# In place keys for the latent products, waits tile by tile, and an end collected in pairs

## The chip, the cores and the metric

The program runs on one core of a Trainium2 chip. The core has five engines with a queue of instructions each: TensorE (PE in the profile, its weight loads PEld), VectorE (DVE), ScalarE (ACT), GpSimd (POOL) and SyncE (SP), which here only issues transfers. They meet at semaphores alone. The metric is the device time of the whole program in microseconds (us), less is better, as the median of three runs.

## The reference, cut to what matters

The program is a decoder of two layers over x of 4 sequences of 512 tokens, width 512. Each layer has a self attention, a cross attention to a context of 64 rows, and a feed-forward part; after each of the six the sum with x is normalised. Only the last two parts are touched:

```python
# cross attention of layer 1, 16 heads, keys of 64 rows per sequence
attn = softmax(scores)                                     # b h s l
ctx_c = jnp.einsum('bhsl,bld->bhsd', attn, kv_r)           # kv_r: 64 x 128 per sequence
ctx_lat = jnp.einsum('bhsd,hkd->bhsk', ctx_c, w_kc_kv)
ctx = ctx_lat.transpose(0, 2, 1, 3).reshape(Bv, Sv, H * K)
return ctx @ Wo.T
# experts of layer 1: two of 8 experts per token
out = jnp.zeros_like(hs).at[token_slots].add(out_rows * scores_sorted[:, None])
# and after each
x = _layernorm(x + part)
```

## The kernel before, in words

The 2048 tokens are 16 tiles of 128 rows; four tiles are a batch (one sequence). resid holds x for all 16 tiles. Every product with fp32 accuracy is three fp16 matmuls (mm3, lines 119 to 121): high by high, high by low and low by high parts.

The end of the cross attention (tensor_e, scalar_e, vector_e) reorders the algebra. For each head the kernel first makes em = w_kc_kv by Wo (product, lines 1901 to 1904). Then, for each of the four batches b, it makes the latent products z = kv_r[b] by em, eight pairs of heads (lines 1927 to 1936), six matmuls of 64 columns of weights for a pair. The weights are the batch's rows of the keys: kb_hi and kb_lo, one buffer each, into which ScalarE (line 2035) and VectorE (line 2179) copy the batch's slice of kvr_hi and kvr_lo before the batch. z goes to a ring of four PSUM banks; ScalarE takes the high part (ez_hi, line 2039), VectorE the low part (ez_lo, line 2182), and the low part frees the bank (the wait in line 1930). ScalarE begins with a batch when the last output of the batch before is made (line 2036), since ez_hi is written over. After the eight pairs come the outputs: four tiles, eight mm3 each, attention weights (ept) by ez (lines 1940 to 1948). VectorE adds each tile to resid (line 2197) and takes its statistics. Between the tiles stand pieces of the next part: turning rows for the router (tensor_rows, L2426), the router's logits (tensor_logits, L2439), ranks and lists. In VectorE's queue a batch is: kb_lo, the eight ez_lo, pieces of the router, four tiles of add and statistics.

The experts' part (tensor_f and so on) runs 46 steps of 128 gathered rows. Each step's outcome is scattered to ybuf in HBM by GpSimd (line 2676). At the end the second half of the tokens, tiles 8 to 15, is collected: when all scatters have landed, SyncE loads f_back from ybuf, for a batch of four tiles the first expert's rows and then the second's (back, line 2364). For each tile ScalarE scales the first (first, line 2596), GpSimd adds it to resid (add, line 2679), VectorE adds the second, scaled (total, line 2837) and takes statistics (lines 140 to 143). When the four tiles of a batch are ready ScalarE takes the deviations (line 2605), VectorE inverts them and makes the shift (shift, lines 2849 and 2850), ScalarE normalises tile by tile (final, line 2610), and SyncE stores the batch (store, line 2376).

Of the kernel before, what the change touches and what calls it, by code (L numbers as in the profile page):

```python
# [7 lines left out]
ALU = mybir.AluOpType  # L8
# [3 lines left out]
P = 128  # L12
B, S, D = 4, 512, 512
KC = D // P
ST = S // P
# [49 lines left out]
def build(nc, io):  # L65
# [11 lines left out]
    with ctx:  # L77
# [1605 lines left out]
        kb_hi = at("kb_hi", 97.5, [LK], F16)  # L1683
        kb_lo = at("kb_lo", 97.75, [LK], F16)
# [126 lines left out]
        def tensor_e(pe):  # L1811
# [112 lines left out]
            for b in range(B):  # L1924
                pe.wait_ge(e_kbhi, b + 2)
                pe.wait_ge(e_kblo, b + 2)
                for hp in range(PAIRS):
                    n = PAIRS * b + hp
                    if n >= 4:
                        pe.wait_ge(e_zlo, n - 3)  # L1930
                    for w, x, start, stop in ((kb_hi, em_hi, True, False), (kb_hi, em_lo, False, False),
                                              (kb_lo, em_hi, False, True)):
                        for a in range(2):
                            last = nc.tensor.matmul(banks[64 * a:64 * a + 64, Z_BANKS[hp % 4], :], w[:, :], x[:, 2 * hp + a, :],
                                                    start=start, stop=stop)
                    last.then_inc(e_z, 1)
                if b >= 2:
                    tensor_logits(pe, ST * (b - 1) - 1)
                pe.wait_ge(e_zlo, PAIRS * (b + 1))
                for t in range(ST):  # L1940
                    n = ST * b + t
                    if n >= 2:
                        pe.wait_ge(e_added, ST + n - 1)
                    for hp in range(PAIRS):
                        x = bass.ts(t, P)
                        last = mm3(pe, banks[:, Z_OUT[t % 2], :], ept[:, b, 0, hp, x], ept[:, b, 1, hp, x], ez_hi[:, hp, :],
                                   ez_lo[:, hp, :], hp == 0, hp == PAIRS - 1)
                    last.then_inc(e_out, 1)
                    if 1 <= b <= 2:
                        tensor_rows(pe, ST * (b - 1) + t)  # L1950
                        if t:
                            tensor_logits(pe, ST * (b - 1) + t - 1)
                    if b == 3 and t == 0:
                        tensor_ranks(pe, 0)
                    if b == 3 and t == 2:
                        tensor_inverse(pe, 0)

        def scalar_e(act):
# [75 lines left out]
            for b in range(B):  # L2034
                nc.scalar.copy(kb_hi[:, :], kvr_hi[:, b, :]).then_inc(e_kbhi, 1)
# [46 lines left out]
        def vector_e(vec, step):  # L2082
# [95 lines left out]
            def batch(b):  # L2178
                nc.vector.tensor_scalar(kb_lo[:, :], kvr_lo[:, b, :], 1.0, None, ALU.mult).then_inc(e_kblo, 1)
# [134 lines left out]
        y_second = [Again(e_in[0].sem, 16 * 12), Again(e_in[1].sem, 16 * 12), Again(d_stack[0], 12 * 16 * 2 * B), Again(d_stack[1], 12 * 16 * 2 * B)]  # L2314
# [38 lines left out]
        def sync_f(sp):  # L2353
# [15 lines left out]

            def scattered(tiles):  # L2370
                for i in range(3):
                    sp.wait_ge(y_out[i], 16 * len(range(i, tiles, 3)))
# [38 lines left out]
            back(2)  # L2411
            back(3)
            store(2)
            store(3)
            sp.wait_ge(stored, 16 * B)
# [154 lines left out]
        def scalar_f(act):  # L2570
# [25 lines left out]
            def first(tile):  # L2596
                b = tile // ST
                act.wait_ge(g_take.sem, g_take.past(b // 2 + 1))
                act.wait_ge(y_in[b], 16)
# [48 lines left out]
            for b in range(2, B):  # L2648
                deviations(b)
                for tile in range(ST * b, ST * (b + 1)):  # L2650
                    final(tile)
# [148 lines left out]
        def vector_f(vec, step):  # L2800
# [36 lines left out]
            def total(tile):  # L2837
                b = tile // ST
                vec.wait_ge(g_second.sem, g_second.past(tile + 1))
                vec.wait_ge(y_second[b].sem, y_second[b].past(16))  # L2840
# [32 lines left out]
            for b in range(2, B):  # L2873
                for tile in range(ST * b, ST * (b + 1)):
                    total(tile)
                if b == B - 1:
                    shift(2)
            shift(3)

# [194 lines left out]
```

## Time and profile before

| | us |
|---|---|
| median of 3 runs (2155.83 to 2156.37) | 2155.91 |
| time of the profiled execution | 2152.35 |
| its span in the trace | 2150.6 |
| PE busy | 1877.8 (87%) |
| DVE busy | 1463.8 (68%) |
| ACT busy | 812.8 (38%) |
| POOL busy | 627.3 (29%) |

The span is what the records cover, from the first to the last; the profiled execution's own time is 1.75 us above it. Matmuls are pipelined: a matmul of 512 columns is shown with 0.38 us, and the next begins 0.22 us later. The mean clock granted to TensorE over the span was 0.959 of full speed.

### The profile page before, as it was taken

The page shows a single profiled execution, that of the slowest core. Times are in us where ns is not written, and L with a number is a line of the kernel's source. Part 1 is how long each engine was busy: PE and PEld are TensorE (multiplying, and loading weights), DVE is VectorE, ACT ScalarE, POOL GpSimd, SP SyncE. Part 2 cuts the span into 40 slices and gives each one's busy share as a digit, 9 for nine tenths or more (in the row PEclk, how much of TensorE's full clock was granted, in tenths as well). Part 3 has the DMA queues.
Part 4 walks back from the last instruction along what each step waited for, and adds up shares of the span by engine and source line. Part 5 has one row for each costly group of instructions (what it writes and reads, how often), then busy time and mean ns, then how long its engine had stood idle before and what let it go on. Part 6 is the DMA issues. An engine that isn't in the chain of part 4 may idle for free.

```text
span 2150.6 us, 31748 instructions
## 1 busy us (share of the span) xinstructions
PE 1877.8 (87%) x11190; PEld 940.1 (44%) x11190; DVE 1463.8 (68%) x2387; ACT 812.8 (38%) x1249; POOL 627.3 (29%) x434
## 2 busy tenths in 40 slices
PE   7999576659989999689998899999999978999991
PEld 3444343334434444355555444444444434455550
DVE  5567776677885343567575699999999965634453
ACT  3334335452222332355454332222222243254463
POOL 2200000007997002233131033333333301144552
PEclk9999898979999999999999999999999989999996
DMA  7322001212443000020001000000000032333344
GB/s 286 118 78 78 6 8 71 78 64 76 152 172 118 1 1 3 22 70 18 21 18 32 27 19 25 19 24 20 23 24 18 24 111 84 144 117 107 129 148 148
DMA packets 52722, 145.26 MB, mean 68 GB/s; under 512 B 8826, under 2 KB 15738, under 8 KB 48384
## 3 DMA queue, kind: packets, MB, share of 16 engines
q1 hardware_dynamic: 45248, 123.26, 16.6%
q0 software_dynamic: 7360, 20.46, 3.0%
q8 instruction: 74, 1.21, 0.2%
q14 instruction: 40, 0.33, 0.1%
HBM read 108.03 MB, written 33.03 MB: 66 GB/s over the span
## 4 chain that ended last, share of the span: by engine, by line
PE 50%; issue 23%; DVE 14%; POOL 6%; ACT 5%; DMA 1%; POOLq 0%; DVEq 0%; ACTq 0%; SPq 0%
PE banks L119 9%; PE banks L120 9%; PE banks L121 9%; POOL e_p L1773 6%; PE banks L951 4%; PE banks L949 4%; PE banks L1409 3%; PE banks L961 2%; PE banks L963 2%; DVE resid L151 2%; DVE d_nmax L1564 1%; PE banks L1306 1%; DVE ch_lo L1039 1%; DVE bn_raw L140 1%; PE banks L1375 1%
## 5 line engine op out<-in xcount | busy, mean ns | idle before, releaser
L1773 POOL TENSOR_TENSOR e_p<-e_p,e_t 128x512 f32<-128x512 f32 x128 | 161.5, 1273 | 326.9 <-DVE e_t L2098 326.3
L949 PE MATMUL banks<-xT_hi,wc 128*128 128x512 f16 x512 | 195.1, 381 | 2.9 <-DVE c_hid L1034 1.9
L951 PE MATMUL banks<-xT_lo,wc 128*128 128x512 f16 x512 | 195.1, 381 | 0.0
L2090 DVE TENSOR_TENSOR e_p<-banks,e_cos 128x512 f32<-128x512 f32 x192 | 131.2, 683 | 13.7 <-PE banks L121 13.7
L2098 DVE TENSOR_TENSOR e_t<-banks,e_sin 128x512 f32<-128x512 f32 x192 | 131.1, 683 | 0.0
L505 POOL TENSOR_SCALAR raw<-raw 128x2048 f32<-128x2048 f32 (+2 forms) x8 | 26.8, 3350 | 316.8 <-DMA raw<-wd 279.1
L1564 DVE TENSOR_REDUCE d_nmax<-banks 128x1 f32<-128x384 f32 (+1 forms) x192 | 88.6, 502 | 42.2 <-PE banks L1377 42.1
L1034 DVE SCALAR_TENSOR_TENSOR c_hid<-banks,tern,c_silu 128x512 f32<-128x512 f32 x64 | 47.8, 746 | 98.3 <-PE banks L951 94.7
L1039 DVE TENSOR_TENSOR ch_lo<-c_hid,ch_hi 128x512 f16<-128x512 f32 x64 | 83.1, 1299 | 43.8 <-ACT ch_hi L1005 43.8
L1504 ACT ACTIVATE d_prob<-banks 128x512 f32<-128x512 f32 x160 | 93.8, 602 | 42.5 <-PE banks L1391 40.6
L1970 ACT ACTIVATE eq_hi<-banks 128x512 f16<-128x512 f32 x64 | 38.1, 597 | 174.8 <-PE banks L121 174.8
L961 PE MATMUL banks<-wc,ch_hi 128*128 128x512 f16 x256 | 97.1, 379 | 5.8 <-DVE ch_lo L1039 3.5
L1839 PE MATMUL banks<-e_p,e_g 128*64 128x512 f32 x384 | 92.0, 614 | 10.0 <-DVE kr_lo L2060 5.5
L119 PE MATMUL banks<-eq_hi,ew 128*128 128x512 f16 x256 | 97.3, 380 | 1.0 <-DVE resid L1585 1.0
L119 PE MATMUL banks<-xT_hi,ew 128*128 128x512 f16 x256 | 97.0, 379 | 0.0
L121 PE MATMUL banks<-xT_hi,ew 128*128 128x512 f16 x256 | 97.0, 379 | 0.0
L121 PE MATMUL banks<-eq_hi,ew 128*128 128x512 f16 x256 | 97.0, 379 | 0.0
L120 PE MATMUL banks<-xT_lo,ew 128*128 128x512 f16 x256 | 97.0, 379 | 0.0
L120 PE MATMUL banks<-eq_lo,ew 128*128 128x512 f16 x256 | 97.0, 379 | 0.0
L963 PE MATMUL banks<-wc,ch_lo 128*128 128x512 f16 x256 | 97.0, 379 | 0.0
L1005 ACT CAST ch_hi<-c_hid 128x512 f16<-128x512 f32 x64 | 39.5, 617 | 144.4 <-DVE c_hid L1034 144.4
L1375 PE MATMUL banks<-d_ks,d_qs 128*128 128x512 f16 (+3 forms) x256 | 70.0, 315 | 21.4 <-DVE d_nmax L1564 12.9
(387 smaller groups left out, 5052.9 us busy)
## 6 DMA issues: line engine op xcount, KB each, us to landing
raw<-wc SPq DMA_DIRECT2D x24, 1024.0 KB, 4.8
e_raw<-we SPq DMA_DIRECT2D x48, 320.0 KB, 2.9
p_raw<-wf SPq DMA_DIRECT2D x16, 768.0 KB, 5.6
wsplit<-p_cut SPq DMA_DIRECT2D x16, 768.0 KB, 4.0
f_w<-wsplit SPq DMA_DIRECT2D x16, 768.0 KB, 7.3
f_back<-ybuf SPq DMA_DIRECT2D x6, 1024.0 KB, 9.2
xT_raw<-xT SPq DMA_DIRECT2D x4, 1024.0 KB
wa_raw<-wa SPq DMA_DIRECT2D x4, 1024.0 KB, 10.5
```

The lines of the kernel that those rows point to most:

```text
L119: nc.tensor.matmul(out, w_hi, x_hi, start=start, stop=False)
L120: nc.tensor.matmul(out, w_hi, x_lo, start=False, stop=False)
L121: return nc.tensor.matmul(out, w_lo, x_hi, start=False, stop=stop)
L949: nc.tensor.matmul(banks[:, w, :], wc[:, KC * w + k, bass.ts(e, P)], xT_hi[:, k, bass.ts(b, S)], start=k == 0, stop=False)
L951: last = nc.tensor.matmul(banks[:, w, :], wc[:, KC * w + k, bass.ts(e, P)], xT_lo[:, k, bass.ts(b, S)], start=False, stop=k == KC - 1)
L961: nc.tensor.matmul(banks[:, 4 + t, :], ch_hi[:, n % 2, bass.ts(t, P)], wc[:, 8 + e // 4, bass.ts(e % 4, D)], start=e == 0, stop=False)
L963: last = nc.tensor.matmul(banks[:, 4 + t, :], ch_lo[:, n % 2, bass.ts(t, P)], wc[:, 8 + e // 4, bass.ts(e % 4, D)], start=False, stop=e == ...
L1039: nc.vector.tensor_tensor(ch_lo[:, n % 2, :], c_hid[:, n % 2, :], ch_hi[:, n % 2, :], ALU.subtract)\
L1564: last = nc.vector.tensor_reduce(d_nmax[:, t, pair + a:pair + a + 1], bank[:, first:first + (t + 1) * P], AX.X, ALU.max, negate=True)
L1773: nc.gpsimd.tensor_tensor(e_p[:, a, c, :], e_p[:, a, c, :], e_t2[:, c, :], ALU.add)\
L2090: nc.vector.tensor_tensor(e_p[:, a, c, :], banks[:, c, :], e_cos[:, c, :], ALU.mult).then_inc(e_rot, 1)
L2098: nc.vector.tensor_tensor(e_t2[:, c, :], banks[:, QC - c, :], e_sin[:, QC - 1 - c, :], ALU.mult)\
```

## The change

The buffers kb_hi and kb_lo and the copies into them are gone: the latent products take their weights from kvr_hi[:, b, :] and kvr_lo[:, b, :] themselves, and TensorE's two waits for the copies go. The wait for all eight ez_lo, ahead of a batch's outputs, becomes one wait per pair of heads inside the first tile of outputs.

At the end SyncE loads tiles 8 to 15 in four pairs of tiles, the first expert's rows and the second's for each pair, eight transfers with a semaphore each. VectorE makes the shift of batch 2 after tile 12 and no longer after tile 15. Tiles 14 and 15 are normalised by VectorE, from mean and inverse deviation, while ScalarE does tiles 12 and 13. The last batch is stored in two transfers of two tiles, both issued when all four tiles are ready.

```diff
-        kb_hi = at("kb_hi", 97.5, [LK], F16)
-        kb_lo = at("kb_lo", 97.75, [LK], F16)
...
             for b in range(B):
-                pe.wait_ge(e_kbhi, b + 2)
-                pe.wait_ge(e_kblo, b + 2)
                 for hp in range(PAIRS):
                     n = PAIRS * b + hp
                     if n >= 4:
                         pe.wait_ge(e_zlo, n - 3)
-                    for w, x, start, stop in ((kb_hi, em_hi, True, False), (kb_hi, em_lo, False, False),
-                                              (kb_lo, em_hi, False, True)):
+                    for w, x, start, stop in ((kvr_hi, em_hi, True, False), (kvr_hi, em_lo, False, False),
+                                              (kvr_lo, em_hi, False, True)):
                         for a in range(2):
-                            last = nc.tensor.matmul(banks[64 * a:64 * a + 64, Z_BANKS[hp % 4], :], w[:, :], x[:, 2 * hp + a, :],
+                            last = nc.tensor.matmul(banks[64 * a:64 * a + 64, Z_BANKS[hp % 4], :], w[:, b, :], x[:, 2 * hp + a, :],
                                                     start=start, stop=stop)
                     last.then_inc(e_z, 1)
                 if b >= 2:
                     tensor_logits(pe, ST * (b - 1) - 1)
-                pe.wait_ge(e_zlo, PAIRS * (b + 1))
                 for t in range(ST):
...
                     for hp in range(PAIRS):
+                        if t == 0:
+                            pe.wait_ge(e_zlo, PAIRS * b + hp + 1)
...
-                nc.scalar.copy(kb_hi[:, :], kvr_hi[:, b, :]).then_inc(e_kbhi, 1)
...
-                nc.vector.tensor_scalar(kb_lo[:, :], kvr_lo[:, b, :], 1.0, None, ALU.mult).then_inc(e_kblo, 1)
...
+            def back_pair(pair):
+                tile = HT + 2 * pair
+                b, t = tile // ST, tile % ST
+                for i in range(2):
+                    first = i * HTOK + 2 * pair * P
+                    sp.dma_start(f_back[b][:, i, t:t + 2, :], ybuf[1][first:first + 2 * P, :].rearrange("(t p) d -> p t d", p=P))\
+                        .then_inc(pair_in[pair][i].sem, 16)
...
-            back(2)
-            back(3)
+            for pair in range(HT // 2):
+                back_pair(pair)
             store(2)
-            store(3)
-            sp.wait_ge(stored, 16 * B)
+            sp.wait_ge(g_final, ST * B - 2)
+            sp.wait_ge(f_shifted, B + 2)
+            for tile in (NT - 4, NT - 2):
+                sp.dma_start(out[:, tile:tile + 2, :], resid[:, tile:tile + 2, :]).then_inc(stored, 16)
+            sp.wait_ge(stored, 16 * (B + 1))
...
-                for tile in range(ST * b, ST * (b + 1)):
+                for tile in range(ST * b, ST * (b + 1) if b < B - 1 else NT - 2):
                     final(tile)
...
             for b in range(2, B):
                 for tile in range(ST * b, ST * (b + 1)):
                     total(tile)
-                if b == B - 1:
-                    shift(2)
+                    if tile == ST * (B - 1):
+                        shift(2)
             shift(3)
+            for tile in range(NT - 2, NT):
+                nc.vector.tensor_scalar(resid[:, tile, :], resid[:, tile, :], ln_stat[:, tile, 0:1], ln_inv[:, tile:tile + 1],
+                                        ALU.subtract, ALU.mult).then_inc(f_shifted, 1)
```

TensorE's queue where the latent products of a batch end and its outputs begin, before:

```order
L1934 MATMUL banks<-em_hi,kb_hi 64x512 [waits e_zlo]
L1934 MATMUL banks<-em_hi,kb_hi 64x512
L1934 MATMUL banks<-em_lo,kb_hi 64x512 x2
L1934 MATMUL banks<-em_hi,kb_lo 64x512 x2
L119 MATMUL banks<-ez_hi,ept 128x512 [waits e_zlo]
L120 MATMUL banks<-ez_lo,ept 128x512
L121 MATMUL banks<-ez_hi,ept 128x512
L119 MATMUL banks<-ez_hi,ept 128x512
```

The same place in the changed kernel:

```order
L1930 MATMUL banks<-em_hi,kvr_hi 64x512 [waits e_zlo]
L1930 MATMUL banks<-em_hi,kvr_hi 64x512
L1930 MATMUL banks<-em_lo,kvr_hi 64x512 x2
L1930 MATMUL banks<-em_hi,kvr_lo 64x512 x2
L119 MATMUL banks<-ez_hi,ept 128x512 [waits e_zlo]
L120 MATMUL banks<-ez_lo,ept 128x512
L121 MATMUL banks<-ez_hi,ept 128x512
L119 MATMUL banks<-ez_hi,ept 128x512 [waits e_zlo]
```

No matmul has moved. The wait ahead of the first output was for the eighth ez_lo and is now for the first, and each further pair of heads has its own.

VectorE's queue from batch 0 to batch 1, before (the statistics of tile 3, the copy, the low parts):

```order
L140 BN_STATS bn_raw<-resid 128x6 [waits e_added]
L142 BN_AGGR bn_mv<-bn_raw 128x2 [waits vec_step]
L143 TENSOR_SCALAR ln_stat<-bn_mv 128x2 [waits vec_step]
L2179 TENSOR_SCALAR kb_lo<-kvr_lo 128x64
L2182 TENSOR_TENSOR ez_lo<-banks,ez_hi 128x512 [waits e_zhi] x8
```

The copy stands behind the last statistics of the batch before, and TensorE waited for it. In the changed kernel that row is gone and nothing else has moved there.

VectorE's queue from tile 12 to the end, in the changed kernel (resid is the tile, f_back the rows loaded from ybuf, ln_inv and f_shift the inverse deviation and the shift):

```order
L143 TENSOR_SCALAR ln_stat<-bn_mv 128x2 [waits vec_step]
L2864 RECIPROCAL ln_inv<-ln_dev 128x4 [waits ln_devs]
L2865 SCALAR_TENSOR_TENSOR f_shift<-ln_stat,ln_inv 128x4 [waits vec_step]
L2856 SCALAR_TENSOR_TENSOR resid<-f_back_213,f_take,resid 128x512 [waits c_gate,b_kvhi]
...
L143 TENSOR_SCALAR ln_stat<-bn_mv 128x2 [waits vec_step]
L2864 RECIPROCAL ln_inv<-ln_dev 128x4 [waits ln_devs]
L2865 SCALAR_TENSOR_TENSOR f_shift<-ln_stat,ln_inv 128x4 [waits vec_step]
L2895 TENSOR_SCALAR resid<-resid,ln_stat,ln_inv 128x512 x2
```

Before, both pairs of RECIPROCAL and SCALAR_TENSOR_TENSOR stood behind the last statistics, and VectorE ended with them.

## Rows read from the trace of the kernel before

**Rows 1.** Windows of all engines: stretch, its length, busy time, PEclk, DMA share, GB/s.

```profile
1950.00:2100.00 150.00, 149.80 (x996) 80.01 (x995) 74.28 (x173) 74.62 (x152) 75.30 (x71) 1.00 0.39 129
2100.00:2151.00 51.00, 7.05 (x38) 3.16 (x36) 18.79 (x39) 18.33 (x29) 14.99 (x12) 0.61 0.41 151
```

**Rows 2.** Timeline, TensorE, batches 0 to 3: start, length, instruction, [idle before <-releaser].

```profile
1754.48 0.41 PE L1934 MATMUL banks<-em_hi,kb_hi 128*64 128x512 f16 x2 [1.59 <-DVE kb_lo L2179]
...
1759.44 0.41 PE L1934 MATMUL banks<-em_hi,kb_lo 128*64 128x512 f16 x2
1761.26 0.39 PE L119 MATMUL banks<-ez_hi,ept 128*128 128x512 f16 x1 [1.40 <-DVE ez_lo L2182]
...
1784.72 0.41 PE L1934 MATMUL banks<-em_hi,kb_hi 128*64 128x512 f16 x2 [2.57 <-issue]
...
1791.50 0.39 PE L119 MATMUL banks<-ez_hi,ept 128*128 128x512 f16 x1 [1.40 <-DVE ez_lo L2182]
...
1796.69 0.61 PE L2426 MATMUL banks<-f_half,xr 128*128 128x128 f16 x8
...
1816.53 0.41 PE L1934 MATMUL banks<-em_hi,kb_hi 128*64 128x512 f16 x2 [1.47 <-issue]
...
1823.68 0.20 PE L2439 MATMUL banks<-f_rhi,fxT 128*128 128x8 f16 x2 [1.78 <-ACT fxT L2562]
```

**Rows 3.** Timeline, the other engines, from batch 0 to batch 1.

```profile
1784.45 0.17 DVE L2179 TENSOR_SCALAR kb_lo<-kvr_lo 128x64 f16<-128x64 f16 x1
1786.27 5.17 DVE L2182 TENSOR_TENSOR ez_lo<-banks,ez_hi 128x512 f16<-128x512 f32 x8 [1.65 <-ACT ez_hi L2039]
...
1785.65 5.06 ACT L2039 CAST ez_hi<-banks 128x512 f16<-128x512 f32 x8 [25.03 <-PE banks L1934]
...
1793.98 4.72 POOL L2655 TENSOR_TENSOR xr<-resid,xr 128x512 f16<-128x512 f32 x4 [77.33 <-ACT xr L2556]
```

**Rows 4.** TensorE in batch 2: a window, and two matmuls of the timeline.

```profile
1825.00:1826.00 1.00, 1.00 (x4) 0.29 (x2) 1.00 (x1) 0.60 (x2) 1.00 (x2) 0.50 0.03 8
...
1826.11 0.63 PE L120 MATMUL banks<-ez_lo,ept 128*128 128x512 f16 x1
1826.54 0.63 PE L121 MATMUL banks<-ez_hi,ept 128*128 128x512 f16 x1
```

**Rows 5.** Timeline of the end: loads, scaling, adding, statistics, normalising.

```profile
2111.01 2.68 SPq L2367 DMA_DIRECT2D f_back<-ybuf  x4
2116.74 2.56 ACT L2601 ACTIVATE f_back<-f_back,f_take 128x512 f32<-128x512 f32 x4 [8.76 <-DMA f_back<-ybuf]
2117.55 5.38 POOL L2681 TENSOR_TENSOR resid<-resid,f_back 128x512 f32<-128x512 f32 x4 [7.81 <-ACT f_back L2601]
2119.66 0.92 DVE L2841 SCALAR_TENSOR_TENSOR resid<-f_back,f_take,resid 128x512 f32<-128x512 f32 x1 [15.35 <-DMA f_back<-ybuf]
...
2121.70 1.25 DVE L143 TENSOR_SCALAR ln_stat<-bn_mv 128x2 f32<-128x2 f32 x1
...
2123.15 5.68 POOL L2681 TENSOR_TENSOR resid<-resid,f_back 128x512 f32<-128x512 f32 x4 [0.23 <-ACT f_back L2601]
...
2125.89 1.83 DVE L2841 SCALAR_TENSOR_TENSOR resid<-f_back,f_take,resid 128x512 f32<-128x512 f32 x1
...
2128.84 0.17 DVE L143 TENSOR_SCALAR ln_stat<-bn_mv 128x2 f32<-128x2 f32 x1
...
2136.63 0.17 DVE L143 TENSOR_SCALAR ln_stat<-bn_mv 128x2 f32<-128x2 f32 x1
...
2138.93 0.17 DVE L143 TENSOR_SCALAR ln_stat<-bn_mv 128x2 f32<-128x2 f32 x1
...
2139.41 2.93 ACT L2610 ACTIVATE resid<-resid,f_shift,ln_inv 128x512 f32<-128x512 f32 x4 [8.12 <-DVE f_shift L2850]
...
2142.96 2.93 ACT L2610 ACTIVATE resid<-resid,f_shift,ln_inv 128x512 f32<-128x512 f32 x4 [0.44 <-DVE f_shift L2850]
```

**Rows 6.** Lines asked alone: the store's landing, and VectorE's normalising (min/median/max ns).

```profile
DMA to landing us min/median/max: 4.2/4.3/4.9
...
L151 DVE TENSOR_SCALAR resid<-resid,ln_stat,ln_inv x64: 534/540/4097, 221.7 to 1254.2; 128x512 f32<-128x512 f32 x64
```

More of the change, by code:

```diff
@@ L2313, in build @@
         y_in = [sem(f"y_in{b}") for b in range(B)]
-        y_second = [Again(e_in[0].sem, 16 * 12), Again(e_in[1].sem, 16 * 12), Again(d_stack[0], 12 * 16 * 2 * B), Again(d_stack[1], 12 * 16 * 2 * B)]
+        y_second = [Again(e_in[0].sem, 16 * 12), Again(e_in[1].sem, 16 * 12)]
+        pair_in = [[Again(y_in[2], 0), Again(y_in[3], 0)],
+                   [Again(d_stack[0], 12 * 16 * 2 * B), Again(d_stack[1], 12 * 16 * 2 * B)],
+                   [Again(e_in[2].sem, e_in[2].past(16 * 12)), Again(e_in[3].sem, e_in[3].past(16 * 12))],
+                   [Again(e_gp, PAIRS * B), Again(e_gd, PAIRS * B)]]
         g_first = Again(t_cut, 12)
@@ L2598, in first @@
                 act.wait_ge(g_take.sem, g_take.past(b // 2 + 1))
-                act.wait_ge(y_in[b], 16)
+                if b < 2:
+                    act.wait_ge(y_in[b], 16)
+                else:
+                    loaded = pair_in[(tile - HT) // 2][0]
+                    act.wait_ge(loaded.sem, loaded.past(16))
                 rows = f_back[b][:, 0, tile % ST, :]
@@ L2839, in total @@
                 vec.wait_ge(g_second.sem, g_second.past(tile + 1))
-                vec.wait_ge(y_second[b].sem, y_second[b].past(16))
+                loaded = y_second[b] if b < 2 else pair_in[(tile - HT) // 2][1]
+                vec.wait_ge(loaded.sem, loaded.past(16))
                 nc.vector.scalar_tensor_tensor(out=resid[:, tile, :], in0=f_back[b][:, 1, tile % ST, :], scalar=f_take[:, 1, tile:tile + 1],
```

## The prediction

> **What bounds the kernel now.** I read the windows first, over the stretches that the edits touch and what follows them. From 1950 to 2100 us TensorE is busy for 149.80 of 150 us [rows 1]; the reader is to see that whatever TensorE gains ahead of that stretch arrives at its end undiminished, if nothing there waits for something with a time of its own. In the last 51 us TensorE is busy for 7.05: there the end is a chain of loads, VectorE, ScalarE and a store. Then I read TensorE's timeline over the four batches for its idle times [rows 2], the other engines' over the same stretch for what ended them [rows 3], and the timeline of the end [rows 5].
>
> **The latent products, batch by batch.** Between the matmuls of a batch TensorE has two holes. The first is ahead of the latent products: 2.57 us at batch 1 and 1.47 us at batches 2 and 3 (one row stands for both) [rows 2]. The view gives it no releaser, but the copy kb_lo, the last thing that TensorE waits for, starts at 1784.45 for 0.17 us and TensorE starts at 1784.72 [rows 2, 3]. The second is ahead of the outputs, 1.40 us at batches 0 and 1, ended by the last ez_lo [rows 2].
>
> *Batch 0.* The latent products start without kb_lo, which ended TensorE's wait there [rows 2] and is 0.17 us long [rows 3], a little of it beside the operation ahead: 0.15. They end with the pair at 1759.44, so TensorE could issue the next matmul at about 1759.55; the first output starts at 1761.26. It then needs ez_lo of pair k at 0.65 k us later (three matmuls of 0.216), while VectorE makes them at 5.17/8 = 0.65 apart, four pairs ahead. No new stall: 1.70. Together 1.85.
>
> *Batch 1.* TensorE can begin at 1782.0. VectorE is free for ez_lo when the statistics of tile 3 are through, at 1784.45, where kb_lo stood, and no longer at 1786.27. It is then the pace: the latent product of pair 7 needs bank 3 free, so the fourth ez_lo, at 1784.45 + 3 x 0.65 + 0.69 = 1787.1, and ends its issue 0.65 later, at 1787.75. Outputs start there and not at 1791.50: 3.75. What is late next is the router: TensorE turns rows after the first tile of outputs, at 1796.69 before, and with outputs 5.19 us long this is now 1792.94. The rows come from GpSimd (first of four of 1.18 us, so ready at 1795.16), behind ScalarE's last ez_hi, which ended at 1785.65 + 5.06 = 1790.71 and now ends at 1787.1 + 0.93 + 0.6 = 1788.65, 2.06 sooner. Rows are ready at 1793.1, 0.15 to 0.25 late. Gain 3.55.
>
> *Batches 2 and 3.* The first hole goes: 1.47 idle, 1.6 from start to start. The second is ended by ScalarE's fxT for the logits (1.78 us at 1823.68 [rows 2], the like in batch 3), which stands ahead of the outputs in TensorE's queue and behind the eight ez_hi in ScalarE's. It moves with them, and the tile by tile wait brings nothing here. 1.6 each, 3.2.
>
> The eight waits of a first tile are satisfied when TensorE comes to them. The latent products have such a wait ahead of pairs 4 to 7 already and keep their spacing (48 matmuls from 1754.48 to 1759.55, 0.108 each). I take 0; bounds 0 and 32 x 0.04 = 1.3. Keys read in place have the same 64 columns per partition: 0. The four ScalarE copies go from beside TensorE's outputs: 0. Sum of the part: 1.85 + 3.55 + 3.2 = **8.6**. If the new waits hid nothing, it would be 8.6 - 1.7 - 1.9 = 5.0; so 5.0 to 8.6.
>
> **The clock.** In batch 2 the granted clock is 0.50 at 1825 to 1826, 1.2 GHz, after TensorE had been idle for 1.47 and 1.78 us within nine; the two matmuls there start 0.43 apart and not 0.216 [rows 4], and about eight of them do: 1.7 us lost. Batches 1 and 3 have the same two holes and stay at full clock. With one hole gone the loss may go too. Not in the sum; bounds -1.7 and +1.7.
>
> **The end, from the last scatter on (2111.01).** *Loads.* The first transfer of 1 MB landed 5.7 us after the issue, the second, for which VectorE waited, 2.92 us later [rows 5]. In pairs of half the size, the first expert's rows of tiles 8 and 9 land half a spacing sooner, at 2115.3, and the second's at 2116.7. ScalarE's first scaling to GpSimd's start is 0.81, GpSimd's add 5.38/4 = 1.35: tile 8 is there for VectorE at 2117.45, against 2119.66: gain 2.2. All later pairs land 2.9 us apart, faster than VectorE takes two tiles (2 x 1.95). Eight issues for four, at 2.68/4 = 0.67 each, end at 2116.4, hidden by the transfers.
>
> [...]
>
> *VectorE's eight tiles.* Undisturbed a tile takes (2136.63 - 2128.84)/4 = 1.95. From 2119.66 to 2138.93 they took 19.3, so 3.7 beyond 8 x 1.95. The reader is to see where: 128x2 elements in 1.25 us and not 0.17, an addition in 1.83, each while GpSimd adds (2117.55 to 2128.83) [rows 5]. In the change GpSimd still has eight adds, and VectorE starts at the end of the first, not in the second, and each addition meets an add that has just begun. I expect four to five such stalls of 1.1, so 5.0; bounds 2.2 and 8 x 1.1 = 8.8. Loss against before 1.3.
>
> The Trainium skill, "SBUF — State Buffer", section "Who interferes with whom", says that the ports VectorE shares with GpSimd are an exclusive lock and that the second to issue blocks fully. By that rule, the trace agrees (1.25 us is one GpSimd add). It speaks against this change: collecting in pairs lets the two engines run side by side for longer.
>
> *Behind tile 15.* shift(2) moves ahead of tile 13, 0.4 us still in VectorE's queue, with its deviations long made: 0.4 between tiles and no wait. ScalarE's four finals of batch 2, which stood from 2139.41 to 2142.34 on the path, now lie beside tiles 13 to 15 (5.85 us), cover enough. After the last statistics: deviations, inverse and shift, 2142.34 to 2142.96 = 0.62, and 0.1 to get there. Then ScalarE's two finals, 2.93/2 = 1.5, beside VectorE's two of 0.54 [rows 6]. Then the store: from ScalarE's end, 2145.89, to the span's end, 2150.6, 4.7 (4.3 in the median [rows 6]); in two halves I take the same plus one issue of 0.38 less the smaller last piece: 4.7, bounds 4.2 and 5.3. Behind the last statistics: 11.6 before (2139.0 to 2150.6), 6.95 now. Gain 4.65, less the 0.4 of shift: 4.25.
>
> Sum of the end: 2.2 - 1.3 + 4.25 = 5.15, say **5.2**, between 1.4 and 8.
>
> **The sum.** 8.6 + 5.2 = 13.8. The profiled execution's own 2152.35 becomes 2138.5 (span 2136.8). It lies 3.56 under the median of the runs, 2155.91; the same gain on the median gives **2142.1 us**.
>
> **Rivals.** (A) *The clock stays up in batch 2*: 1.7 more, 2140.4. For it: one of its two holes is gone. Against: the longer remains.
> (B) *The tile by tile wait hides nothing*: TensorE goes on waiting as a block, or the first tile runs at VectorE's pace with gaps. 3.6 less: 2145.7. Against: the ring leaves VectorE four pairs ahead.
> (C) *The port of VectorE and GpSimd takes the end's gain*: every statistic and every addition is blocked once per tile, 8.8 of stalls: 3.8 less, 2145.9. For it: each of the first three tiles in [rows 5] was hit.
> (D) *Slower.* TensorE's work in the batches becomes a string with small gaps, bound to VectorE, and the clock falls to 1.2 GHz there. Each matmul of 512 columns then costs 0.43 for 0.216 [rows 4]. It decides from 13.8/0.213 = 65 such matmuls; one batch's outputs are 96, 20.5 us: 2142.1 + 20.5 = 2162.6. Against: in batches 0 and 1, with both holes, the outputs kept 0.216.
> (E) *Nothing arrives*: the gain of the batches is lost at the start of the experts' steps to a transfer with its own time, and (C) holds: 2142.1 + 8.6 + 3.8 = 2154.5. Against: 149.80 of 150 us busy, and the gathers hang on VectorE's lists, which move with TensorE.
>
> **How the numbers follow.** Forecast 0.55, A 0.14, B 0.10, C 0.14, D 0.03, E 0.04. The forecast's own range is 2139.5 to 2144.5. Eight in ten, with A, B and C: 2138.3 to 2146.8. A measurement of this kernel can tell 0.2%, 4.3 us, from no change; faster means below 2151.6. The first four cases lie there, 0.93, with a little of E: 0.93; within 0.04, slower 0.03.
>
> **What would show it.** TensorE's idle time ahead of the latent products of batches 1 to 3 under 0.5 us; outputs following them with no hole in batches 0 and 1, and 1.8 us with ScalarE's fxT as its end in 2 and 3; L2426 of batch 1 with a short wait for GpSimd; VectorE's first addition of the end 6.4 us after the first load's issue, with at least four instructions stretched by over 1 us; ScalarE's finals of tiles 8 to 11 beside tiles 13 to 15; 7 us from the last statistics to the end. It is wrong if TensorE waits for ez_lo inside a first tile, if the clock row shows 0.50 over a batch's outputs, or if the pairs land over 3.9 us apart.

## The result and the profile after

| | before, us | changed, us |
|---|---|---|
| median of 4 runs each, side by side | 2155.87 (2151.47 to 2156.37) | 2136.28 (2135.20 to 2140.44) |
| time of the profiled execution | 2152.35 | 2136.44 |
| its span | 2150.6 | 2134.6 |
| latent products of batch 0 to the first load of the end | 356.53 | 346.75 |
| first load of the end to the span's end | 39.59 | 33.62 |

The ratio is 0.9915, with 95% interval 0.9899 to 0.9931. The forecast was 2142.1, a gain of 13.8 us, with 8 in 10 between 2138.3 and 2146.8. The direction was right, the gain was larger: 19.6 between these medians, 15.9 between the two profiled executions. The time lies below the range. Two executions, one of the kernel before at 6424.50 us and one of e2 at 2417.42, lie far from all others and stand in no ratio or range below.

The page of the changed kernel, its head and the line of the granted clock (40 slices of 53.4 us, in tenths):

```profile
span 2134.6 us, 31742 instructions
PE 1878.9 (88%) x11190; PEld 937.1 (44%) x11190; DVE 1465.0 (69%) x2385; ACT 810.9 (38%) x1243; POOL 627.4 (29%) x434
...
PEclk9999898979999999799999999999999989999996
```

TensorE has 1.1 us more of busy time, yet its last matmul ends 9.9 us sooner (2097.4 for 2107.4), and what stands behind it, the end, is 6 us shorter. The busy totals don't show the gain: it lies in waits and, as the experiments show, in where the granted clock is low.

TensorE in the four batches, timeline of the changed kernel, answering to [rows 2] (start, length, instruction, idle before and its releaser):

```profile
1754.23 0.41 PE L1930 MATMUL banks<-em_hi,kvr_hi 128*64 128x512 f16 x2 [1.41 <-DVE em_lo L2172]
...
1759.54 0.39 PE L119 MATMUL banks<-ez_hi,ept 128*128 128x512 f16 x1
...
1780.36 0.41 PE L1930 MATMUL banks<-em_hi,kvr_hi 128*64 128x512 f16 x2
...
1785.81 0.39 PE L119 MATMUL banks<-ez_hi,ept 128*128 128x512 f16 x1
...
1791.02 0.62 PE L2436 MATMUL banks<-f_half,xr 128*128 128x128 f16 x8
...
1809.33 0.41 PE L1930 MATMUL banks<-em_hi,kvr_hi 128*64 128x512 f16 x2
...
1816.48 0.20 PE L2449 MATMUL banks<-f_rhi,fxT 128*128 128x8 f16 x2 [1.78 <-ACT fxT L2572]
```

The reader is to see which brackets are gone. No wait stands ahead of the latent products of batches 1 and 2 (2.57 and 1.47 us before), and none ahead of the first outputs of batches 0 and 1 (1.40 each before). The one that ScalarE's fxT ends, 1.78 us ahead of the logits in batch 2, has stayed to the hundredth.

VectorE and GpSimd from batch 0 to batch 1, changed kernel, answering to [rows 3]:

```profile
1782.28 0.17 DVE L143 TENSOR_SCALAR ln_stat<-bn_mv 128x2 f32<-128x2 f32 x1
1782.35 4.87 DVE L2177 TENSOR_TENSOR ez_lo<-banks,ez_hi 128x512 f16<-128x512 f32 x8
...
1789.76 4.72 POOL L2669 TENSOR_TENSOR xr<-resid,xr 128x512 f16<-128x512 f32 x4 [70.19 <-ACT xr L2566]
```

The low parts now follow the statistics at once. GpSimd's first router row is made at 1789.76 + 1.18 = 1790.94, 0.08 us before TensorE turns it at 1791.02, without a wait.

The end, timeline of the changed kernel, answering to [rows 5]:

```profile
2100.98 4.04 SPq L2374 DMA_DIRECT2D f_back<-ybuf  x8
2105.11 1.33 ACT L2615 ACTIVATE f_back<-f_back,f_take 128x512 f32<-128x512 f32 x2 [7.04 <-DMA f_back<-ybuf]
2105.91 11.30 POOL L2695 TENSOR_TENSOR resid<-resid,f_back 128x512 f32<-128x512 f32 x8 [6.09 <-ACT f_back L2615]
2107.21 1.75 DVE L2856 SCALAR_TENSOR_TENSOR resid<-f_back,f_take,resid 128x512 f32<-128x512 f32 x1 [12.81 <-POOL resid L2695]
...
2110.07 1.26 DVE L143 TENSOR_SCALAR ln_stat<-bn_mv 128x2 f32<-128x2 f32 x1
...
2113.10 1.25 DVE L143 TENSOR_SCALAR ln_stat<-bn_mv 128x2 f32<-128x2 f32 x1
2114.26 1.83 DVE L2856 SCALAR_TENSOR_TENSOR resid<-f_back,f_take,resid 128x512 f32<-128x512 f32 x1
...
2121.59 2.93 ACT L2624 ACTIVATE resid<-resid,f_shift,ln_inv 128x512 f32<-128x512 f32 x4 [1.92 <-DVE f_shift L2865]
...
2127.59 0.17 DVE L143 TENSOR_SCALAR ln_stat<-bn_mv 128x2 f32<-128x2 f32 x1
...
2128.41 1.00 DVE L2895 TENSOR_SCALAR resid<-resid,ln_stat,ln_inv 128x512 f32<-128x512 f32 x2
2128.53 1.52 ACT L2624 ACTIVATE resid<-resid,f_shift,ln_inv 128x512 f32<-128x512 f32 x2 [0.44 <-DVE f_shift L2865]
2130.07 0.89 SPq L2424 DMA_DIRECT2D out<-resid  x2
```

VectorE begins 6.23 us after the first load is issued (8.65 before), four of its instructions are stretched while GpSimd adds without a break from 2105.91 to 2117.21, ScalarE normalises batch 2 beside tiles 13 to 15, and from the last statistics to the end it is 7.01 us (11.67 before).

### The profile page after: what moved, and what is told of

It reads as the page before. It is cut to its first block, busy times and chain, and to the rows that moved or that the text cites. A ratio compares the mean times of both kernels' runs of the same rounds, so it can differ in the third digit from the quotient of the medians.

```text
span 2134.6 us, 31742 instructions
## 1 busy us (share of the span) xinstructions
PE 1878.9 (88%) x11190; PEld 937.1 (44%) x11190; DVE 1465.0 (69%) x2385; ACT 810.9 (38%) x1243; POOL 627.4 (29%) x434
## 4 chain that ended last, share of the span: by engine, by line
PE 51%; issue 23%; DVE 14%; POOL 6%; ACT 4%; DMA 1%; SPq 0%; POOLq 0%; DVEq 0%; ACTq 0%
PE banks L119 9%; PE banks L121 9%; PE banks L120 9%; POOL e_p L1771 6%; PE banks L951 4%; PE banks L949 4%; PE banks L1409 3%; PE banks L961 2%; PE banks L963 2%; DVE resid L151 2%; DVE d_nmax L1564 1%; PE banks L1930 1%; DVE ch_lo L1039 1%; DVE bn_raw L140 1%; PE banks L1306 1%
## 5 line engine op out<-in xcount | busy, mean ns | idle before, releaser
L1837 PE MATMUL banks<-e_p,e_g 128*64 128x512 f32 x384 | 91.2, 610 | 10.1 <-DVE kr_lo L2056 5.5
```

## How the experiments were read

The time of the whole kernel wanders by 7 to 9 us from execution to execution, so each trace was also cut at instructions that no edit touches. B is the stretch from the first latent product of batch 0 to the issue of the first load of the end, C from there to the span's end. The batch lengths lie between the first latent products of two batches.

| | batch 0, 1, 2 | B | C |
|---|---|---|---|
| before | 30.24, 31.81, 34.17 | 356.53 | 39.59 |
| e12, before again | 30.24, 33.50, 34.16 | 358.13 | 39.55 |
| changed | 26.13, 28.97, 30.95 | 346.75 | 33.62 |
| e1, changed again | 26.13, 28.96, 30.94 | 346.69 | 34.63 |
| e2, latent part only | 26.13, 28.96, 30.95 | 345.08 | 40.51 |
| e3, end only | 30.24, 33.49, 34.17 | 358.14 | 34.16 |
| e4, keys in place only | 27.60, 30.42, 32.63 | 351.60 | 40.61 |
| e10, the same again | 27.60, 30.42, 32.63 | 351.16 | 39.42 |
| e9, tile waits only | 28.77, 30.36, 32.47 | 351.51 | 39.51 |
| e7, loads in pairs only | 30.24, 31.80, 34.17 | 358.16 | 37.99 |
| e8, tail only | 30.24, 33.49, 34.18 | 358.39 | 35.36 |
| e5, changed, fxT sooner | 26.13, 28.97, 29.10 | 341.73 | 33.72 |
| e11, e5 with direct statistics | 26.13, 28.97, 29.10 | 341.83 | 29.77 |
| e6, changed, small adds | 26.13, 28.97, 30.94 | 346.73 | 28.90 |
| f1, block wait in 0 and 1 | 27.60, 30.41, 32.63 | 351.16 | 33.90 |
| f3, the same again | 27.60, 30.42, 32.63 | 351.19 | 33.67 |
| f2, block wait in 2 and 3 | 26.13, 28.96, 30.95 | 346.87 | 33.74 |
| f4, the same again | 26.12, 28.97, 30.94 | 345.21 | 33.41 |

## Do the two parts add up? (e1, e2, e3, e12)

e1 is the changed kernel and e12 the kernel before, each once more. e2 has the first part of the diff alone (weights from kvr_hi and kvr_lo, waits pair by pair), e3 the rest alone.

> The changed kernel once more, nothing edited, beside new runs of the kernel before: it asks whether the 19.6 us between the two medians are the change. The profiled executions differ by 15.9 us (2152.35 and 2136.44), and each kernel's runs so far lie on two levels some 4 us apart: before 2151.5 and 2155.9, changed 2136.0 and 2140.4. Theory L (two levels, which either kernel takes by chance): runs of both kernels fall on both levels again, level to level the difference is 15.5 to 16, and the ratio of medians comes out anywhere between 0.9905 and 0.9945. Rival M (the change also takes the kernel out of the upper level): before stays near 2155.9 in nearly all runs, changed near 2136, the ratio is 0.991 again.

> Only the part on the latent products: keys read in place and the waits tile by tile; the end as before. Theory: in the trace the start of the experts' steps comes 10.0 to 10.4 us sooner, of which 8.6 to 8.8 are idle times of TensorE that are gone and 1.6 the half clock in batch 2, if that stays away; all of it arrives at the end, so 10 us less than before at the same level (8.4 with the half clock back). Rival M (the upper level is left because of this part): 14 us less. Rival E of the prediction (lost again on the way to the end): under 5.

> Only the part on the end: loads in pairs, the shift of batch 2 after tile 12, tiles 14 and 15 on VectorE, the store in two halves; the latent products as before. Theory: 5.9 to 6.0 us less than before at the same level, as the trace of the changed kernel has it from the last scatter on (39.6 us before, 33.6 now). By the prediction's sum 5.2. Rival: the store or the loads depend on when they run, and the part alone gives under 4.

> The kernel before itself, for one more trace. Theory C: half clock in batch 2 again, 34.2 for the batch. And on the scatter of both kernels over some 7 us: the first latent product of batch 0, ahead of which nothing is edited, starts anywhere between 1749.7 and 1759.5, by the half clock that TensorE had in earlier stretches (200 to 500, 850 to 1250 us); from there to the end 396 to 399 for the kernel before, 380 to 381.5 for the changed one.

Measured: e1 2139.50 (6 runs, 2134.70 to 2141.32), ratio 0.9928 [0.9915, 0.9942]; e2 2143.19 (the median of 6, the far one among them; the others 2137.12 to 2146.21), 0.9953 [0.9939, 0.9967]; e3 2149.09, 0.9975 [0.9966, 0.9984]; e12 2154.13 in one run. The kernel before had a median of 2154.8 beside the first three.

In us the ratios are 15.5 (12.5 to 18.3), 10.1 (7.1 to 13.1) and 5.4 (3.4 to 7.3): within these intervals the parts add up, as TensorE's busy stretch in [rows 1] said they would. The two levels that e1's expectation spoke of aren't there: the runs of the kernel before fill the range from 2150.6 to 2159.9. This second measurement of the gain, 15.5, holds 13.8 in its interval, so whole times alone don't settle whether the gain was larger than forecast. The segments do.

The table shows the two parts apart: e2 has B of the changed kernel and C of the one before, e3 the reverse. As a mean over the traces whose latent part is as before, B is 357.9 (five: before, e12, e3, e7, e8); where it is as changed, 346.2 (six: changed, e1, e2, e6, f2, f4; the block wait of f2 and f4 costs nothing, as shown below). C is 39.9 with the end as before (six: before, e12, e2, e4, e9, e10) and 33.9 with the changed one (eight: changed, e1, e3, e5, f1 to f4). That is 11.7 and 6.0, against 8.6 and 5.2 forecast. So most of what was missed lies in B.

## Keys or waits, and a stretch at half clock (e4, e10, e9)

e4 and e10 are one kernel: the keys are read in place, the block wait stays, nothing else changes. e9 has the waits pair by pair and keeps the copies. The end is as before in all three.

```diff
 the latent part of e4 and e10, against the changed kernel
+                pe.wait_ge(e_zlo, PAIRS * (b + 1))
                 for t in range(ST):
...
-                        if t == 0:
-                            pe.wait_ge(e_zlo, PAIRS * b + hp + 1)
```

> Only the keys read in place: copies and their waits gone, but one wait for all eight low parts ahead of the outputs, as before. Theory: the hole ahead of the latent products goes in batches 1 to 3, the hole ahead of the outputs stays, bound to VectorE: batch 0 gains 0.2, batch 1 1.8 to 2.3 (VectorE starts 1.82 sooner), batches 2 and 3 1.6 each: 5.2 to 5.7 less than before at the same level, and the half clock in batch 2 decides on another 1.6. By the prediction's rival B 5.0.

> The kernel before with the tile by tile wait alone (copies of the keys and their waits as before). Two questions. Sizes: the hole ahead of the outputs goes in batches 0 and 1, 1.5 from first latent product to first output each in batch 0 and 1.3 in batch 1, nothing in 2 and 3. Clock: in all traces so far with the hole ahead of the latent products (4) the half clock came in batch 2, and in 2 of the 4 in batch 1 as well; in none of 5 with both edits. Theory C (each of the two idle times counts, the clock falls in batch 2 as long as one of 1.4 us or more stands ahead of its products or in batch 1): half clock in batch 2, a batch of 34.2. Rival (chance): 32.6.

> The keys in place alone, once more, for the clock. In its first trace batch 2 had the half clock though the hole ahead of its latent products was gone; the one ahead of the outputs of batch 1 was there. Theory C: again, batch 2 takes 32.6 and not 31.0. Rival (chance): 31.0.

Measured: e4 2147.55, ratio 0.9969 [0.9957, 0.9981]; e9 2151.07 and e10 2147.86 in one run each. Keys in place take batch 0 from 30.24 to 27.60, 2.64 for an idle time of 2.57. The waits take a further 1.47 there, for one of 1.40 (1.70 forecast). B is 351.4 in e4 and e10, 6.5 less than 357.9, where 5.2 to 5.7 was expected; 1.0 of it is a stretch at half clock in batch 1, told below.

Batch 2 doesn't fit. There the waits should bring nothing, since fxT ends the idle time, yet with them it is shorter by 32.63 - 30.95 = 1.68 with keys in place, and by 34.17 - 32.47 = 1.70 with the copies. Windows over the start of batch 2's outputs, e4 (stretch, length, busy time of PE, PEld, DVE, ACT, POOL, granted clock, DMA share, GB/s):

```profile
1818.00:1820.00 2.00, 2.00 (x8) 0.73 (x6) 2.00 (x4) 1.49 (x3) 1.48 (x2) 0.60 0.02 4
1820.00:1822.00 2.00, 2.00 (x7) 0.74 (x6) 0.29 (x2) 1.94 (x3) 2.00 (x2) 0.55 0.41 155
```

The same in the changed kernel:

```profile
1818.00:1820.00 2.00, 2.00 (x11) 0.88 (x9) 1.22 (x3) 1.43 (x3) 2.00 (x3) 1.00 0.26 97
1820.00:1822.00 2.00, 2.00 (x11) 0.91 (x10) 0.81 (x2) 1.11 (x2) 2.00 (x2) 1.00 0.50 187
```

With the block wait the granted clock is 0.60 and 0.55 here, so for most of the time at its lower level, 0.50 or 1.2 GHz, and 8 and 7 matmuls are counted where 11 are otherwise. That is the 1.7 us of [rows 4], and the prediction's case A, held at 0.14. That the idle time ahead of the latent products is enough to bring it was a theory after e4; e9 keeps that idle time and keeps full clock, so it fell. Windows of e9, over the second idle time of batch 2 (2.23 busy of 4) and the outputs behind it:

```profile
1822.00:1826.00 4.00, 2.23 (x26) 1.08 (x23) 3.96 (x9) 3.55 (x8) 0.48 (x1) 1.00 0.03 8
1826.00:1830.00 4.00, 4.00 (x20) 1.81 (x19) 2.03 (x5) 2.62 (x4) 4.00 (x4) 1.00 0.36 137
```

## Which block wait lowers the clock (f1 to f4)

f1 and f3 put the block wait back in batches 0 and 1 alone, f2 and f4 in 2 and 3 alone, all else as changed.

```diff
+                if b < 2:          # f2, f4: b >= 2
+                    pe.wait_ge(e_zlo, PAIRS * (b + 1))
                 for t in range(ST):
...
-                        if t == 0:
+                        if t == 0 and not (b < 2):
```

> The changed kernel with the wait for all eight low parts put back ahead of the outputs of batches 0 and 1 alone; batches 2 and 3 keep the waits pair by pair. Seen so far: TensorE runs batch 2 partly at the 0.5 clock (its length 32.6 and not 30.95 us with keys in place) in every trace of a kernel with the block wait in all batches, and in no trace of one without. Theory H (what decides is the idle time of 1.4 us ahead of the outputs of batches 0 and 1, before the trouble): batch 0 lasts 27.6, batch 1 30.4, batch 2 32.6, first kept transfer 351.3 us after the first latent product. Theory W (what decides is the wait in batch 2 itself): batch 2 lasts 30.95 and the transfer comes at 349.6. Theory R (neither, it was chance over few executions): no pattern over the four kernels of this call.

> The changed kernel with the wait for all eight low parts put back ahead of the outputs of batches 2 and 3 alone. Theory H: batches 26.13, 28.97 and 30.95 us long, as in the changed kernel, no stretch at the 0.5 clock in batch 2. Theory W: batch 2 lasts 32.6, 1.7 longer, with PEclk about 0.55 for 3 to 4 us at the start of its outputs.

> As the first kernel of this call, once more, so that the pattern is not read from one execution. Theory H: batch 2 lasts 32.6 again. Theory W: 30.95. Theory R: it differs from its first execution.

> As the second kernel of this call, once more. Theory H: batch 2 lasts 30.95 again. Theory W: 32.6. Theory R: it differs from its first execution.

Measured, one run each: f1 2142.67, f3 2143.12, f2 2135.30, f4 2138.37. Window of f1 and then of f2 over the start of batch 2's outputs:

```profile
1822.00:1824.00 2.00, 2.00 (x6) 0.65 (x5) 1.74 (x4) 1.45 (x3) 2.00 (x2) 0.50 0.01 4
```

```profile
1816.00:1818.00 2.00, 2.00 (x11) 0.88 (x9) 1.87 (x4) 1.45 (x4) 1.90 (x2) 1.00 0.01 4
```

The theory that the idle times ahead of the outputs of batches 0 and 1 decide (H) gave every number: batch 2 lasts 32.63 in f1 and f3, and 30.95 and 30.94 in f2 and f4, whose own block wait costs nothing, since fxT is later. The theory that the wait in batch 2 decides (W) is out, and with the repeats so is chance (R). Over all traces: with the block wait in batches 0 and 1, batch 2 is slowed in 9 of 9 (before, e3, e4, e7, e8, e10, e12, f1, f3); without it in 0 of 9 (changed, e1, e2, e5, e6, e9, e11, f2, f4). Why this wait, with 1.4 us of idle time behind it, shows as a lower clock one or two batches later stays open. The length of the idle time isn't all: e9 has a longer one, 2.57 us, ahead of batch 1's latent products, and full clock in batch 2. Nor was the wait put back in batch 0 or in batch 1 alone.

Where copies and block wait stand together, batch 1 is hit too in three of five traces: 33.5 and not 31.8 in e3, e8 and e12. That is another 1.0 us on average (three times 1.7 over five traces) which the profiled execution of before, by luck, doesn't show.

## The wait for fxT (e5)

The prediction read that only ScalarE's order keeps the second idle time in batches 2 and 3. e5 moves fxT ahead of the eight ez_hi there:

```diff
                 act.wait_ge(e_out, 1 + ST * b)
+                if b >= 2:
+                    scalar_turned(act, ST * (b - 1) - 1)
                 for hp in range(PAIRS):
...
-                if b >= 2:
-                    scalar_turned(act, ST * (b - 1) - 1)
```

> The changed kernel, and in batches 2 and 3 ScalarE turns the router's last rows of the batch before (fxT) ahead of the eight ez_hi and no longer behind them. Theory: the hole of 1.8 us (batch 2) and 1.6 us (batch 3) ahead of the outputs, which fxT ends, goes, and then the tile by tile wait has something to hide there too: from the first latent product to the first output 5.5 and not 7.47 and 7.28, so 3.3 to 3.8 us less in the trace, less up to 0.2 where fxT delays the first ez_hi; the median 3 to 4 under that of the changed kernel, with the scatter of some 7 us that both kernels have. Rival: VectorE's ez_lo are the bound there and the hole only changes its name: under 0.5.

Measured: 2132.53, ratio 0.9898 [0.9882, 0.9915]. TensorE in batch 2 of e5:

```profile
1815.25 0.20 PE L2449 MATMUL banks<-f_rhi,fxT 128*128 128x8 f16 x2
...
1815.57 0.38 PE L119 MATMUL banks<-ez_hi,ept 128*128 128x512 f16 x1
```

No bracket: batch 2 is 1.85 us shorter and the first output of batch 3 comes 1.7 sooner. B falls by 5.0 (346.7 to 341.7), more than these 3.5. The other 1.5 is a further stretch at half clock, at the first matmuls of the experts' steps, 120 to 124 us behind the first latent product: it is there in changed, e1, e6 and f2, and not in e2, f4, e5 and e11. f2 and then f4, which are one code:

```profile
1873.20:1876.60 3.40, 3.40 (x9) 1.18 (x8) 0.00 (x0) 0.00 (x0) 0.64 (x1) 0.50 0.53 170
```

```profile
1878.30:1881.70 3.40, 3.40 (x23) 1.81 (x22) 0.60 (x2) 0.79 (x2) 0.63 (x1) 1.00 0.52 177
```

B is 346.87 in f2 and 345.21 in f4. Whether e5's edit takes the stretch away or chance did, two traces with that edit can't tell. All five traces whose latent part is as before have it, from 128 to 130 us on.

## The end: loads, tail, port (e7, e8, e6)

e7 has only the loads in pairs. e8 has only the moved shift, VectorE's two tiles and the split store. e6 is the changed kernel with GpSimd's adds of tiles 8 to 15 cut to 8 of 512 columns; it leaves out the rest of that sum.

```diff
 e6, line shortened
+                w = slice(0, D if tile < HT else 8)
-                nc.gpsimd.tensor_tensor(resid[:, tile, :], resid[:, tile, :], f_back[...][:, 0, tile % ST, :], ALU.add)
+                nc.gpsimd.tensor_tensor(resid[:, tile, w], resid[:, tile, w], f_back[...][:, 0, tile % ST, w], ALU.add)
```

> The kernel before with the loads in pairs alone (shift, finals and store as before). Theory: from the issue of the first load to VectorE's first addition 5.9 to 6.3 and not 8.5 to 8.65; VectorE's eight tiles 20 to 21 (4 or 5 stretched instructions), the tail 11.7 as before: the end 38 to 38.9 for 39.6 to 40.6. In batch 2 the half clock, as in every trace so far in which TensorE idles 1.4 us ahead of that batch's or the batch before's outputs or products, so a batch of 34.2.

> The kernel before with the early shift, the finals shared with VectorE and the store in two halves alone (loads as before). Theory: loads to first addition 8.5 to 8.65, the tail behind the last statistics 7.0 for 11.7, VectorE's tiles 0.36 longer: the end 35.3 to 36.3, so this edit carries 4.3 of the 6.1 and the pairs the rest. Half clock in batch 2 as in the run on the pairs.

> The changed kernel, and GpSimd's adds of the tiles 8 to 15 take 8 of 512 columns only (the rest of the first expert's share is left out). Theory (port held by GpSimd's adds): none of VectorE's instructions of the end is stretched, a tile takes 1.95 us, from the first addition to the last statistics 15.4 with the shift and not 20.4 to 21.3; VectorE starts 1.2 sooner; the end is 5.5 to 7 shorter. Rival (the stretching comes from the loads that are landing, or from ScalarE): 3 to 5 stretched instructions remain.

Measured, one run each: e7 2155.81, e8 2154.98, e6 2131.76. C tells more than one run can: 39.9 unchanged, 38.0 with pairs, 35.4 with the tail, 33.9 with both. In e7 VectorE begins 5.87 us after the issue and not 8.5, and its eight tiles take 20.5 for 19.6: of 2.6 us gained 0.9 is given back to GpSimd, within what was expected. In e8 the tail is 7.06 for 11.7.

VectorE, then GpSimd, in e6:

```profile
2106.30 0.75 DVE L2857 SCALAR_TENSOR_TENSOR resid<-f_back,f_take,resid 128x512 f32<-128x512 f32 x1 [11.78 <-DMA f_back<-ybuf]
...
2108.17 0.17 DVE L143 TENSOR_SCALAR ln_stat<-bn_mv 128x2 f32<-128x2 f32 x1
```

```profile
2105.77 0.20 POOL L2696 TENSOR_TENSOR resid<-resid,f_back 128x8 f32<-128x8 f32 x1 [5.83 <-ACT f_back L2615]
```

With adds of 0.20 us none of VectorE's instructions is stretched and its eight tiles take 16.62 us for 20.4. The four stretches of the changed kernel are GpSimd's; they are 4.3 us long together, and 3.8 arrives, since the shift of batch 2 now waits 0.4 for its deviations. C is 28.9, 4.7 below the changed kernel's 33.6: 3.8 from the eight tiles and 1.0 from the start, where VectorE now waits for the second load and no longer for GpSimd's add of tile 8. The theory held and its sizes were too large: 15.4 for the eight tiles (16.62 measured) and 5.5 to 7 for the whole. What loads or ScalarE might do to VectorE is out as the cause: they are all there in e6, and nothing is stretched.

The lock works both ways. In the changed kernel three of GpSimd's eight adds take 1.53 to 1.71 us and not 1.26, each begun while an addition of VectorE was under way.

## Fewer instructions that can be hit (e11)

Of the stretched instructions half are L143, a copy of two columns. e11 is e5 with the statistics of tiles 8 to 15 written where they are wanted:

```diff
-                vector_stats(vec, step, tile)
...
+                step.link(nc.vector.bn_stats(bn_raw[:, :], resid[:, tile, :]))
...
+                nc.vector.bn_aggr(ln_stat[:, tile, :], bn_raw[:, :]).then_inc(ln_stats, 1)
```

> A version meant to beat the changed kernel: fxT ahead of ez_hi as in the run before, and at the end VectorE writes mean and variance of a tile straight into ln_stat, without the copy of 128x2 elements behind them. Theory: the copy costs 0.22 per tile undisturbed, 8 tiles 1.7, and it is one of the two instructions that GpSimd's adds hold up, two or three times 1.1: together 3 to 4.5 less in the end than the run with fxT alone, 29.5 to 30.8 us from the last scatter on for 33.7, a median near 2129. Rival: the held up instruction is then the addition each time, and only the 1.7 are gained, 2131.

Measured: 2130.43 (5 runs, 2126.63 to 2132.76), ratio 0.9876 [0.9858, 0.9895], below both kernels. VectorE at the end of e11:

```profile
2105.16 1.74 DVE L2856 SCALAR_TENSOR_TENSOR resid<-f_back,f_take,resid 128x512 f32<-128x512 f32 x1 [13.09 <-POOL resid L2695]
...
2107.80 0.18 DVE L2862 BATCH_NORM_AGGREGATE ln_stat<-bn_raw 128x2 f32<-128x6 f32 x1
2107.90 0.84 DVE L2856 SCALAR_TENSOR_TENSOR resid<-f_back,f_take,resid 128x512 f32<-128x512 f32 x1
...
2115.19 1.18 DVE L2868 SCALAR_TENSOR_TENSOR f_shift<-ln_stat,ln_inv 128x4 f32<-128x4 f32 x1
...
2121.43 0.18 DVE L2862 BATCH_NORM_AGGREGATE ln_stat<-bn_raw 128x2 f32<-128x6 f32 x1
```

Two are stretched and not four, and from the first addition to the last statistics it is 16.27 us for 20.4, 4.1 less. The stretches are 2.1 and not 4.3 long together, which is 2.2 of it; the copy itself is 0.2 a tile (from tile 11 to tile 12 it is 1.76 us where 1.95 was usual), 1.6 in all; and the last statistics row is now the one ahead of the copy's, 0.2. C is 29.8, for 33.7 in e5, while B is the same, 341.8 and 341.7; the medians of e11 and e5, 2130.43 and 2132.53, were not taken side by side.

## Why the forecast fell short, point by point

**The holes of the batches: right.** Counted from the first latent product, the first output of batch 0 came 1.47 sooner (1.70 forecast), that of batch 1 5.44 (1.70 + 3.75 forecast): 0.23 too much in one place and too little in the next. To the first turning of gathered rows behind batch 3 it is 125.99 before and 115.93 after; less the clock's 1.7 that is 8.4, against 8.45 (the 0.15 of batch 0 lies ahead of the start). The waits cost nothing visible: outputs follow at 0.216 through the first tile. The 0.04 us per wait in the prediction's bound is shown by no run. Batches 0 and 1 kept the clock, and the experts' steps passed the gain on, so B, D and E are out. The router's rows were to be 0.2 late and were in time by 0.08.

**The clock: the step that failed first.** The loss of 1.7 in batch 2 was seen and priced, and then left out of the sum, with the reason that the longer hole of batch 2 remained. f1 to f4 show that the block wait of batch 2 itself doesn't decide and that of batches 0 and 1 does, and the edit took it away. What was argued from the two idle times next to the slow matmuls had no row behind it; batches 1 and 3 of the same trace, with the same two holes and full clock, already spoke against it. With 1.0 on average for batch 1 and 0.5 for the stretch at the experts' first steps (there in 5 of 5 traces and then in 4 of 6, 1.6 each), the clock is 3.2 of the gain, and 8.4 + 3.2 = 11.6 is the 11.7 by which B fell.

**The end: right in its parts, mis-sized by 0.8.** Means of the traces named above: VectorE's start 8.53 to 6.15 after the issue, so 2.4 (2.2 forecast); its eight tiles 19.6 to 20.7, a loss of 1.0 (1.7 forecast, the shift included); the tail 11.7 to 7.0, so 4.65 (4.65). The number of stretched instructions varies between executions of one code: three or five with the end as before, four or five with the changed one. So less was added than the forecast's 1.3, which came from a single trace of the kernel before, one with three. C, the case of eight stretches, is out. By the Trainium skill, "SBUF — State Buffer", section "Who interferes with whom", the ports are an exclusive lock; e6 agrees, with no stretch where the adds are 0.20 us.

**"The same gain on the median": the step that failed next.** The kernel before ran 39 times beside the profiled execution of 2152.35 us, from 2150.6 to 2159.9, median 2154.7; the three runs that the forecast was set on lay within 0.5 us of each other and 1.2 above that. The changed kernel ran ten times, 2134.7 to 2141.3, median 2137.5; the four of the result were 1.2 below that. The difference of all, 17.2, is that of the segments, 11.7 + 6.0 = 17.7. So the 5.8 us between 2142.1 and 2136.28 are 1.2 (the base), 3.2 (clock), 0.8 (end) and 1.2 (the four runs), 6.4, less the 0.5 by which the segments exceed the medians. The 1.2 at either side are luck of the few runs that were drawn, and both made the miss larger. The range had a term for every part of the change and none for the spread of the executions, which by itself is wider (9.3 us) than the range (8.5).

That spread arises in code that no edit touches. Two windows of TensorE ahead of the change, before:

```profile
250.00:300.00 50.00, 28.93 (x183) 17.18 (x181) 35.23 (x41) 17.41 (x25) 0.00 (x0) 0.92 0.00 0
850.00:900.00 50.00, 35.62 (x285) 18.53 (x283) 23.99 (x52) 14.82 (x20) 14.30 (x11) 0.93 0.09 24
```

and e3, identical up to there:

```profile
250.00:300.00 50.00, 30.41 (x180) 18.20 (x177) 34.29 (x39) 17.41 (x25) 0.00 (x0) 0.86 0.00 0
850.00:900.00 50.00, 35.62 (x232) 17.74 (x233) 23.93 (x51) 13.86 (x21) 15.33 (x12) 0.84 0.09 24
```

The last column but two is the granted clock: 0.92 and 0.93 in one, 0.86 and 0.84 in the other, both times where TensorE has idle time. The first latent product of batch 0 comes at 1754.5 in one and 1757.3 in the other, and anywhere from 1749.7 to 1759.5 over the 18 traces. It goes with the time that TensorE had spent at half clock until then, 126 us in the earliest (e2) and 147 in the latest (e8); over all 18 the correlation is 0.82.

## What to carry to other kernels

Price an idle time of TensorE twice: its own length, and the half clock that may follow it, even a batch later; where the trace shows half clock behind a place that is edited, give it a term in the sum, and don't put it at nothing by an argument from the nearest idle times alone. Compare traces from one unedited instruction to another, and give the range a term for the spread of executions that three close runs don't show. Where two engines share a port, count the instructions that can be hit: dropping a copy of two columns per tile saved 4.1 us over eight tiles, and the copies' own time was 1.6 of it.

## What the runs showed of the hardware

- A wait that holds TensorE idle for 1.4 us ahead of the outputs of batches 0 and 1 costs 1.7 us of half clock at the start of batch 2's outputs, over 30 us behind the second of them, in 9 traces of 9; without it, in 0 of 9. Batch 2's own 1.78 us of idle time doesn't bring it (seven of these nine have it), nor do 2.57 us ahead of batch 1's products (e9). Why is open.
- In one and the same code the half clock falls differently in each execution: B is 346.87 in f2 and 345.21 in f4, by a stretch of 3.4 us at 0.50 in one alone, and the kernel before took from 2150.6 to 2159.9 us.
- An instruction of VectorE that was held by a GpSimd add of 1.26 us was prolonged by up to 1.1, and by no less where it handles 128x2 elements (0.17 to 1.25) than where it handles 128x512 (0.75 to 1.83). BATCH_NORM_STATS2 (0.69 to 0.70 us) and BATCH_NORM_AGGREGATE (0.18) were not prolonged in any of these ends, though they ran beside the same adds.
- Eight loads of 512 KB in flight gave ScalarE a pair of tiles every 2.64, 2.88 and 2.71 us, as four of 1 MB gave their data 2.92 apart [rows 5]. The last of the eight had landed 13.5 us after the first issue in the changed kernel (14.7 at most, in e1), the last of the four 13.9 before: once transfers queue, their smaller size cost at most 1 us in all here.
